# Attention scores on four row tiles of TensorE in sessions, a new order of steps, and matmuls of ones ahead of TensorE's waits

### What does this kernel compute?

```python
x = x + xattn(layernorm(x), ctx, ctx, mask)     # B=2, TQ=1024, TK=2048, D=512, H=16 heads of 32
x = x + ffn(layernorm(x))                       # 8 routed experts of width 256, best 2 of 8, and 2 shared ones
...
Q = x_q @ Wq.T + bq; K = x_k @ Wk.T + bk; V = x_v @ Wv.T + bv      # 16 heads each
scores = where(attn_mask, -inf, einsum('bhqd,bhkd->bhqk', Q, K) / sqrt(32))
out = einsum('bhqk,bhkd->bhqd', softmax(scores), V) @ Wo.T + bo
...
gates = softmax(top 2 of (xf @ router_w + router_b))
routed_out + shared_out                         # each expert: (silu(xf @ w1) * (xf @ w3)) @ w2
```

### What was edited?

The padded K goes, with the copies that wrote its blocks. Each score matmul now takes the 32 rows of one head, and four heads in a row use four different groups of 32 rows and four different banks. All 16 heads of a `ONE` tile are scored in one session, those of a `TWO` tile in two sessions of eight; a session waits until the maxima of what lay in its banks are taken. The step `scores` of VectorE is now a step `max` of its own, `keep` is gone, the order of steps is new, and `clock` steps run n matmuls of ones by ones (128 x 512, bf16) into a bank that nothing reads. The same matmuls stand after the count of hidden keys at the start (12) and after the first shared tile (50).

```diff
-    def stat(self, h):
-
-        return H + h if h < self.ahead * self.hpg else h
-
     def at(self, h):
 
         return ((h // self.hpg % self.slots) * self.hpg + h % self.hpg) * self.keys
 
-
-ONE, TWO, WIDE = Width(1, 4, 1, 2), Width(2, 2, 1, 3), Width(KTILES, 1, 4, 0)
+    def session(self, group):
+
+        return group * self.hpg * self.sessions // H
+
+    def score_at(self, h):
+
+        return h // 4 % max(1, DC // self.sessions) * self.keys
+
+
+ONE, TWO, WIDE = Width(1, 4, 1, 1, DC), Width(2, 2, 1, 2, DC // 2), Width(KTILES, 1, 4, H, DC)
 
 
 
 STEPS = {
-    ONE: """new scores 2, next x_turn, new p_turn 1, new pv 0, new keep, old o_turn,
-            new scores 3, old o_proj, new exp 2, new p_turn 2, new pv 1, new exp 3, old h_norm,
-            next q_proj, next q_rest, next mask_rest, new p_turn 3, old h_turn, new pv 2, next scores 0, next exp 0,
-            old router, next scores 1, new sums, new pv 3, next exp 1, new o_norm, next p_turn 0, old rank""",
-    TWO: """new scores 3, new p_turn 1, new exp 2, new scores 4, new pv 0, old o_turn,
-            new p_turn 2, new pv 1, new keep, old o_proj, new exp 3,
-            new scores 5, new p_turn 3, next x_turn, new pv 2, new exp 4,
-            new scores 6, new p_turn 4, next q_proj, new pv 3, new exp 5, old h_norm,
-            new scores 7, new p_turn 5, next q_rest, next mask_rest, new pv 4, new exp 6,
-            next scores 0, new p_turn 6, old h_turn, new pv 5, new exp 7,
-            next scores 1, new p_turn 7, old router, new pv 6, next exp 0,
-            next scores 2, next p_turn 0, new sums, new pv 7, next exp 1, new o_norm, old rank""",
+    ONE: """new p_turn 0, new exp 2, old o_turn, new max 3, new p_turn 1, new exp 3, new pv 0, old o_proj, old o_add,
+            new p_turn 2, new pv 1, new p_turn 3, next x_turn, old h_norm, next q_proj, next mask, new sums,
+            old h_turn, new pv 2, old router, next scores 0, next max 0, next exp 0, new pv 3,
+            next max 1, next exp 1, new o_norm, next max 2, old rank, last clock 12""",
+    TWO: """new p_turn 0, old o_turn, new exp 2, new max 3, new p_turn 1, new pv 0, new exp 3,
+            new p_turn 2, new pv 1, new p_turn 3, new scores 1, new max 4, new exp 4, new pv 2,
+            new max 5, new exp 5, new pv 3, old o_proj, new max 6, new exp 6, new max 7, new exp 7,
+            new p_turn 4, old o_add, next x_turn, new p_turn 5, new pv 4, old h_norm, next q_proj, next q_rest, next mask,
+            new p_turn 6, new pv 5, new p_turn 7, old h_turn, new sums, next scores 0, next max 0, next exp 0, new pv 6,
+            next max 1, next exp 1, old router, new pv 7, new o_norm, next max 2, old rank, last clock 12""",
     WIDE: "new x_turn, new q_proj, "
-          + ", ".join(f"new scores {g}, new exp {g}, " + ", ".join(f"new p_turn {WIDE.cpg * g + c}, new pv {WIDE.cpg * g + c}" for c in range(WIDE.cpg))
+          + ", ".join(f"new scores {g}, new max {g}, new exp {g}, " + ", ".join(f"new p_turn {WIDE.cpg * g + c}, new pv {WIDE.cpg * g + c}" for c in range(WIDE.cpg))
                       for g in range(WIDE.groups))
-          + ", new sums, new o_norm, new o_turn, new o_proj, new h_norm, new h_turn, new router, new rank",
+          + ", new sums, new o_norm, new o_turn, new o_proj, new o_add, new h_norm, new h_turn, new router, new rank",
 }
 
-ENTRY = """next x_turn, old o_turn, next q_proj, next q_rest, old o_proj, next mask_rest,
-           old h_norm, next kv 0, old h_turn, old router, next kv 1, old rank,
-           next scores 0, next exp 0, next scores 1, next exp 1, next p_turn 0, next scores 2"""
-OLD_ALONE = "old o_turn, old o_proj, old h_norm, old h_turn, old router, old rank, old rows_end"
+ENTRY = """next x_turn, next clock 6, old o_turn, next q_proj, next q_rest, old o_proj, old o_add, next mask,
+           old h_norm, next kv 0, old h_turn, old router, next kv 1, old rank, next clock 12,
+           next scores 0, next clock 8, next max 0, next exp 0, next max 1, next exp 1, next max 2"""
+OLD_ALONE = "old clock 4, old o_turn, old o_proj, old clock 12, old o_add, old h_norm, old h_turn, old clock 3, old router, old clock 5, old rank, old clock 14, old rows_end"
 
 
 def steps(order, tiles):
...
                         tile(width, order, {"new": f, "next": f + 1})
                         with engine.Fori(1, TB - 1) as i:
                             tile(width, order, {"old": f + (i - 1), "new": f + i, "next": f + (i + 1)})
-                        tile(width, order, {"old": f + (TB - 2), "new": f + (TB - 1)})
+                        tile(width, order, {"old": f + (TB - 2), "new": f + (TB - 1), "last": f + (TB - 1)})
 
...
-                        if width is WIDE:
-
-                            wait_apart(pool, max_ok, BASE + H * t, pool_waited)
-                            mask_bias(width, bias_v[:], mask1_ok)
-                            pool.sem_inc(mask0_ok, 1)
-                        else:
-
-                            wait_apart(pool, max_ok, BASE + H * t if first else BASE + H * (t - 1) + width.ahead * width.hpg, pool_waited)
-                            mask_bias(width, mask_b[0][:, 0:width.keys], mask0_ok)
-                    if step == "mask_rest":
-
                         wait_apart(pool, max_ok, BASE + H * t, pool_waited)
-                        mask_bias(width, mask_b[1][:, 0:width.keys], mask1_ok)
-                    if step == "o_proj":
+                        mask_bias(width, bias_v[:] if width is WIDE else mask_b[:, 0:width.keys], mask_ok)
+                    if step == "o_add":
                         wait_apart(pool, ln2_var, t + 1, pool_waited)
                         nc.gpsimd.tensor_tensor(ln2[:, 7:8], ln2[:, 8:9], half[:], ALU.pow).then_inc(ln2_std, 1)
                     if step == "rank":
...
 
+            def keep_clock(n):
+
+                for _ in range(n):
+                    nc.tensor.matmul(p_ps[1][:], ones[:], ones[:].unsqueeze(1).to_broadcast([P, DC, P]), start=True, stop=True)
+
 
             pe.wait_ge(consts, 1)
             pe.wait_ge(scan_ok, B)
             nc.tensor.matmul(o_ps[0:1, 0:B * KTILES], ones_col[:], hidden.rearrange("p b k -> p (b k)"),
                              start=True, stop=True).then_inc(hidden_n, 1)
+            keep_clock(12)
 
             def kv_project(m, k_bank, v_bank, src_t, counts):
...
                             pe.wait_ge(ctx_in, 16 * 2 * (b + 1))
                         kv_project(b * 2 + n * width.kv, bank[0], bank[1], ctx_sb[n], width.kv)
+                    if step == "clock":
+                        keep_clock(n)
                     if step == "x_turn":
                         pe.wait_ge(xn_ok, BASE + t + 1)
 
                         if width is WIDE:
                             pe.wait_ge(slot_ok, BASE + t)
-                        elif first:
+                        elif first or width is ONE:
                             pe.wait_ge(max_ok, BASE + H * t)
                         elif width is TWO and "old" in tiles:
                             pe.wait_ge(ln2_step, 3 * tiles["old"] + 1)
@@ -740,11 +737,10 @@
                         turn(q_to, xn).then_inc(x_turned, 1)
                     if step == "o_turn":
                         pe.wait_ge(o_ok, BASE + t + 1)
-                        if width is TWO or "new" not in tiles:
-
-                            pe.wait_ge(slot_ok, BASE + t)
-                            if "new" in tiles:
-                                pe.wait_ge(q_ok, 4 * (tiles["new"] + 1))
+
...
                     if step == "q_proj":
                         pe.wait_ge(xt_ok, t + 1)
@@ -761,31 +757,27 @@
                                                    start=c == 0, stop=c == DC - 1)
                         ins.then_inc(o_proj_ps, 1)
                     if step == "scores":
-                        h0 = n * width.hpg
-                        if n == 0:
-                            pe.wait_ge(q_ok, 4 * t + (4 if width is WIDE or first else 3))
-                            if first:
-
-                                pe.wait_ge(k_ok, BASE + (b + 1) * 2)
-                                pe.wait_ge(v_ok, BASE + (b + 1) * 2)
+
+                        pe.wait_ge(max_ok, BASE + H * t + n * width.scored)
+                        if first and n == 0:
+                            pe.wait_ge(k_ok, BASE + (b + 1) * 2)
+                            pe.wait_ge(v_ok, BASE + (b + 1) * 2)
                         if width is WIDE:
-
-                            pe.wait_ge(max_ok, BASE + H * t + h0)
+                            pe.wait_ge(q_ok, 4 * (t + 1))
                             for k0 in range(0, width.keys, 512):
-                                ins = nc.tensor.matmul(s_ps[:, k0:k0 + 512], q_pad[:, h0 // 4, h0 % 4, :],
-                                                       k_wide[:, h0 // 4, k0:k0 + 512], start=True, stop=True)
```

(116 more changed lines are left out.)

29 lines of the change are left out of this document (14 added, 15 removed).

### What does the profiler show before the change?

The page is one execution under the profiler, slowest core; times in us unless marked ns, Lnnn a source line. Parts: engine busy times, 40 slices in busy tenths (PEclk is TensorE's granted clock), DMA queues, the critical chain, the costliest instruction groups (busy, mean ns, idle before and its releaser), DMA issues.

```text
span 860.0 us, 15370 instructions
## 1 busy us (share of the span) xinstructions
PE 751.7 (87%) x4194; PEld 608.2 (71%) x4195; DVE 512.4 (60%) x1611; ACT 243.7 (28%) x758; POOL 276.1 (32%) x275
## 2 busy tenths in 40 slices
PE   0679999995879999999996649999999998999996
PEld 0567777774668888888874527777777776888885
DVE  6445777674466565676652574444444447677775
ACT  3034444442025444444441002222222231000000
POOL 5322333332312232233311690951800005232230
PEclk9968999998899999999996679999999998999998
DMA  9340111111051010103002612753432323223232
GB/s 334 132 162 26 37 38 37 62 38 41 18 169 31 15 37 25 38 22 125 27 25 72 224 44 92 245 180 104 166 98 98 98 74 86 74 89 94 73 96 75
DMA packets 39487, 75.66 MB, mean 88 GB/s; under 512 B 7632, under 2 KB 13776, under 8 KB 38928
## 3 DMA queue, kind: packets, MB, share of 16 engines
q1 hardware_dynamic: 26688, 40.27, 14.3%
q0 software_dynamic: 7568, 25.43, 9.1%
q10 hardware_dynamic: 5184, 9.44, 3.0%
HBM read 48.65 MB, written 26.48 MB: 87 GB/s over the span
## 4 chain that ended last, share of the span: by engine, by line
PE 58%; DVE 6%; issue 5%; ACT 5%; POOL 0%; ACTq 0%; DVEq 0%; POOLq 0%
PE s_ps L891 12%; PE s_ps L927 9%; PE o_ps L944 5%; PE o_ps L824 4%; PE p_ps L816 4%; PE m_ps L760 3%; PE s_ps L785 3%; PE m_ps L911 3%; ACT probs L993 3%; PE m_ps L753 3%; PE o_ps L911 3%; PE s_ps L845 2%; PE m_ps L688 2%; PE p_ps L688 2%; DVE x_t L1075 1%
## 5 line engine op out<-in xcount | busy, mean ns | idle before, releaser
L993 ACT ACTIVATE probs<-probs,neg_max 128x128 f32<-128x128 f32 (+1 forms) x256 | 113.6, 446 | 65.8 <-DVE neg_max L1207 65.8
L891 PE MATMUL s_ps<-big_r,q_r 128*128 x432 | 105.4, 400 | 0.6 <-DVE q_r L1383 0.6
L785 PE MATMUL s_ps<-big_r,q_r 128*128 128x512 f32 x288 | 95.6, 443 | 7.7 <-DVE bias_v L1162 5.6
L824 PEld LDWEIGHTS o_ps<-bias_v,p_sb 128*128 128x128 f32 x768 | 98.4, 200 | 3.4 <-DVE o_h L1231 2.3
L824 PE MATMUL o_ps<-bias_v,p_sb 128*128 128x32 f32 x768 | 99.6, 275 | 0.0
L891 PEld LDWEIGHTS s_ps<-big_r,q_r 128*128 128x128 f32 x432 | 81.3, 191 | 23.6 <-issue 7.1
L1207 DVE CUSTOM_DVE_ANT_0 probs<-s_ps,bias_v 128x128 f32<-128x128 f32 (+1 forms) x256 | 77.8, 354 | 30.6 <-PE s_ps L785 21.5
L620 POOL DMA_INDIRECT expert_in<-h_sb,slot_u x32 | 32.9, 1029 | 182.6 <-DVE slot_u L1267 177.7
L927 PE MATMUL s_ps<-big_r,q_r 128*128 128x512 f32 x336 | 83.4, 405 | 2.6 <-DVE big_r L1312 1.9
L927 PEld LDWEIGHTS s_ps<-big_r,q_r 128*128 128x128 f32 x336 | 64.3, 195 | 17.0 <-DVE big_r L1312 2.7
L816 PE MATMUL p_ps<-ident,probs 128*128 128x128 f32 x384 | 62.3, 286 | 15.6 <-ACT probs L993 14.0
(11 more groups left out here) (222 smaller groups left out, 1305.7 us busy)
## 6 DMA issues: line engine op xcount, KB each, us to landing
expert_out<-probs ACTq DMA_DIRECT2D x36, 256.0 KB, 2.0
big<-in_L_ffn_routed_w_dram SPq DMA_DIRECT2D x12, 512.0 KB, 7.9
big<-in_L_ffn_routed_w_dram POOLq DMA_DIRECT2D x12, 512.0 KB, 6.0
x_sb<-expert_in SPq DMA_DIRECT2D x19, 256.0 KB, 2.6
xn<-expert_in SPq DMA_DIRECT2D x19, 256.0 KB, 2.8
x_sb<-in_x_dram SPq DMA_DIRECT2D x17, 256.0 KB, 2.6
big<-in_mask_BxSxS_bk_dram SPq DMA_DIRECT2D x4, 1024.0 KB, 9.4
out_dram<-acc SPq DMA_DIRECT2D x16, 256.0 KB, 2.0
```

Of the source, the lines that this page charges most:

```text
L785: ins = nc.tensor.matmul(bank[n % width.banks].rearrange("p (h k) -> p h k", h=width.hpg), q_part[i][:, h0 // 4 * P:(h0 // 4 + 1) * P], k_ ...
L824: ins = nc.tensor.matmul(o_ps[:, h * DH:(h + 1) * DH], p_sb[n % 2][:, k * P:(k + 1) * P], vals[width][:, tile_k * D + h * DH:tile_k * D + ...
L891: ins = nc.tensor.matmul(bank[k], row_part[k][i][:, c * P:(c + 1) * P], big_r[:, ds(at[k] + (ring_at[j] + c * 2 * F), 2 * F)], start=c == ...
L993: nc.scalar.activation(p, p, ACT.Exp, bias=neg_max[:, s:s + 1], scale=-1.0, accum_out=row_sum[:, s:s + 1]).then_inc(exp_ok, 1)
```

### What were the times without the change?

| | |
|---|---|
| median time | 867.36 us (867.31 to 871.45, 3 runs) |
| the profiled execution | 861.82 us, its span 860.0 us |
| PE busy in the span | 751.7 us (87%) |
| DVE, ACT, POOL busy | 512.4, 243.7, 276.1 us |
| PE's part of the chain that ended last | 58% |
| mean granted clock of the core | 0.944 |

### Faster or slower?

The edit cost 11.3% of the run time.

The changed kernel takes 965.15 us (963.29 to 966.89, 4 runs), the kernel before 867.34 us in the same comparison. The ratio is 1.1125, with a 95% interval of 1.1073 to 1.1177: it is 98 us slower, where 28 us of gain were forecast.

What follows compares the result with a forecast made beforehand. TensorE was taken to bound the attention. Of 35 us saved on scores 14 stay after bubbles; with 4 us from the K copies and 10 from the clock, 28 us of gain gave 839 us, range 815 to 859.

Steps and rivals of the forecast that it cites:

- the bound of the attention: Attention stage: TensorE limits the time, busy 49.3 of 50 us in the second batch; shortening its work shortens the stage.
- the chain over maximum and exponent: Attention: the path from scores over maximum and exponent to the transposed probabilities, which limits the gain once it ends last.
- 35 us of TensorE's work go: Attention scores: 96 threes of matmuls cost about 55 us; four row tiles side by side were taken to need 20.
- About half of that comes back as bubbles: Attention: late sessions make TensorE wait, in the first batch for nearly all of the gain; 14 of 35 us remain.
- with it held up I count 10 us: Granted clock, low at starts of the second batch and shared experts, near 60 and 510 us: 10 us gained.
- the other side: Strongest contrary case: row tiles don't overlap, bubbles of 1 to 2 us lower the first batch's clock; 880 us; slower 0.07.
- The matmuls of ones: Dummy TensorE matmuls, claimed to lie in waits and cost little themselves; no separate size given.
- About 4 us: Batch starts: copies into padded K, 1.71 and 2.77 us, become two of full height; gain about 4 us.

### Why was the prediction wrong?

The main cause: the new order of steps makes TensorE wait some 5 us in each tile, 1 to 2 us at a time, and behind such waits the granted clock falls to half, its lower level, and stays there for many microseconds (27 us in one such tile). A tile of the second batch went from 26.75 us at a clock of 1.00 to 38.39 us at 0.68, one of the first from 19.5 us at 1.00 to 24.7 us at 0.78. With the padded scores back and only the new order kept, the kernel still took 961.3 us (1.111 times the kernel before, where the changed kernel is 1.113); with two steps of the kernel before moved so that each of these tiles had 3.8 us of waits, and no matmul changed, it took 938.1 us against 867.5, and the tile 38.24 us at 0.78.

The loss of one tile of the second batch can be taken apart. Row tiles save 3.9 us of its scores at full clock. Waits add 4.7 us (4.9 against 0.2). TensorE's remaining 33.5 us of the tile (38.39 less 4.9) are work that takes about 22.6 us at full clock (26.55 less 3.9), which leaves 10.9 us for the half-clock stretches. This is a remainder, so the three terms add up to the measured 11.64 us by construction. The granted clock checks it: 0.68 over 38.39 us means 24.6 us at half clock; 1.4 us of these are waits, and the other 23.2 us of work cost at most half their length, 11.6 us. Six such steady tiles are 70 us of the 76 us that the batch lost. Worked out in the same way, half clock cost 7.9 us in the tile of the kernel before with 3.8 us of waits put in, where no matmul had changed, and 5.9 us in the tile with padded scores in the new order (37.20 us, from an execution that took 972.8 us). So waits without any row tile bring more than half of it through the clock; some 5 of the 10.9 us came only together with row tiles.

- **TensorE is the bound of the attention, and what shortens its work shortens the stage, until the chain over maximum and exponent ends last.** The bound was right for the kernel before: 0.2 us of waits in a tile. That the chain might end last was named, but only its direct price was counted.
- **With the row tiles, "35 us of TensorE's work go".** This mechanism was right. A session of two banks' worth of heads in the second batch went from 2.85 to 0.91 us, 3.1 times faster. Eight tiles at 3.9 us, and in the first batch 1.3 us each (2.83 us padded, 1.49 in row tiles), give about 42 us at full clock. The Trainium skill, page "TensorE: Matmul & The Clock Gate", section "Measured speedup vs the span model", measures 3.07 times for four row tiles at 512 columns. This case agrees, with 3.1 times at 256. In the first batch, at 128 columns, it was 1.9 times.
- **"About half of that comes back as bubbles"**, the waits of TensorE in each tile. This term was mis-sized. The waits are 4.7 us more in a second-batch tile and about 3 us more in one of the first batch, 60 us over 16 tiles where the forecast had some 20. In the second batch they did not come from maximum and exponent, which were named, but from three transposes into the one bank `m_ps`: that of x waits for the sum of the attention output (1.5 us), that of h for the split of the rest of Q (2.0 us), that of the attention output for the slots of the ranks (1.1 us). Only in the first batch was it mainly the exponents, with 1.7 to 2.5 us ahead of the first transpose of the probabilities. There the waits were to eat nearly all of the gain; with the clock, the stretch from the first scores to those of the second batch became 36 us longer.
- **The clock: "with it held up I count 10 us" of gain.** This is the step that turned the sign. The clock was looked at only where it had been low before, at the starts of the stages. In the place of its 10 us of gain, half clock cost 10.9 us in every steady tile of the second batch. It was not asked what bubbles of 1 to 2 us, which the prediction itself expected in every tile, do to a clock that stood at 1.00 in tiles with 0.2 us of waits. The outcome was named as the other side, at 880 us, with row tiles that do not overlap as its cause and the fall of the clock in the first batch alone; row tiles overlapped, and the clock fell in both batches.
- **The matmuls of ones.** They were to lie in waits and cost little. Without any of them the kernel took 968.2 us, so all of them gained 3 to 6 us, which the spread of the runs does not settle. In one trace of each kernel they gained 6.6 us behind the attention and lost 5.7 us up to its end, 1.8 of them ahead of the first scores, for they also stood in front of work that was ready. They cover the borders of stages and not the waits inside the tiles. With 21 more in each second-batch tile and 19 in each first-batch tile, laid into these waits, the kernel took 894.6 us at a tile clock of 0.89 and 1.00.
- **"About 4 us" for the copies of K.** They fell from 1.71 and 2.77 us to 0.43 and 0.69 us, but the first scores began at 46.85 us as before (46.87), since twelve matmuls of ones stood ahead of them; without these they began at 45.07 us.

On the clock, the same page of the Trainium skill, section "A second HAM failure mode: psum-queue depth-cycling", tells of a kernel whose short idle times between groups of matmuls made the clock go up and down, at a cost in throughput. The traces here agree: no wait within a tile was longer than about 2.5 us, and the clock went down and up in each tile.

What stays open: how much of the clock is due to the lightness of the work itself. In the new order the second-batch tile had 0.82 with padded scores and 0.68 with row tiles, with 4.8 and 4.9 us of waits; but the longest was 1.5 us in the one and 2.0 us in the other. That the clock falls without such waits too is shown by the kernel whose waits were filled with matmuls of ones: it still fell for about 7 us in a tile in which no wait was over 0.31 us, right behind row tiles and matmuls with 32 and 8 columns, and the tile had 0.89. That these light matmuls are the reason is likely and not shown. An order that has row tiles and no waits was tried by moving steps, but new waits of 5.0 us a tile took the place of the old (955.8 us), so what row tiles are worth at full clock in the whole kernel is not measured.

### What carries over to other kernels?

Before reordering a loop in which TensorE has no waits and the full granted clock, list for each step what its bank and its input wait for in the new order: a few waits of 1 to 2 us there can cost, through the clock, about twice their own length on top of it (3.8 us of waits cost 7.9 us more). Work taken off TensorE is a gain only if what feeds it keeps up; otherwise it becomes waits, and lighter work besides. To tell the causes apart, put only the waits into the fast kernel; a slow kernel with its waits filled shows the size, but not whether cover or work did it. And look in its trace for a fall of the clock without a wait: that part is not the waits'.

### What did the runs show of the hardware that was not expected?

- Two waits of 0.9 and 1.0 us, 2.3 us apart, left five of six tiles at a granted clock of 1.00 (29.00 us a tile); with a third of 1.9 us some ten microseconds later the tiles ran at 0.72 to 0.78 (38.2 to 41.2 us). So the price of a wait is not its length: 1.9 us more of waiting cost at least 9.2 us.
- The lower level lasted 27 us. In the changed kernel it began behind the wait that ended at 336.95 us and ended inside the eight 512-column matmuls of the output projection that began at 359.10 us; transposes, row tiles and the 32-column matmuls with the values ran at half clock all through, though TensorE was nearly always busy. It can be shorter: in the one slow tile of the kernel with two waits of 0.9 and 1.0 us put in, it lasted about 7 us and ended inside the 32 matmuls of 128 columns of the projection of Q.
- With the waits filled by matmuls of ones the clock fell for about 7 us in a tile without a wait over 0.31 us, behind some 3 us of row tiles and matmuls with 32 and 8 columns.
- Part of the 2.0 us wait for Q was VectorE beside GpSimd: in the changed kernel the cast of 128 x 256 values took 1.37 us while GpSimd ran a sum of 1.27 us, and 0.29 us right after. The cast was done just behind the sum's end, as these rows of the timeline show; no run here tests it.

```profile
333.67 1.27 POOL L597 TENSOR_TENSOR acc<-x_sb,bo_row 128x512 f32 x1
333.73 1.37 DVE L1173 CAST q_r<-q_buf 128x256 fp32r<-128x256 f32 x1
...
336.07 0.29 DVE L1173 CAST q_r<-q_buf 128x256 fp32r<-128x256 f32 x1
```
